# A ring of four for P, a ring of three for ternary weights, and an earlier second norm in a fused attention and MLP kernel

## The edit

- P has four buffers instead of three; exp N waits for PV N-4, and TensorE runs PV two units behind. At the first unit of a group the projection parts are issued ahead of the PV.
- The fp8 weight tiles have three buffers instead of two; the store of a tile is issued one task behind it instead of two, and its clip waits for the store three before.
- The norms of the first two x tiles of the second sequence are made at tiles 11 and 13 of the first out projection, with statistics in a tile of their own (`mvl`). The sync queue's wait for all stores of `s_x1` moves from ahead of the second sequence's transposes to ahead of one of its weight loads.
- The stores of `s_x1` are issued from the sync queue instead of GpSimd's, interleaved with the residual loads.
- In the prologue the x and weight loads go ahead of the twelve small loads of scales and biases, and the constant computed from those is made during the first stage.
- The fp8 weights lie in another order in SBUF (`w8_place`), and seven of the twelve chunks instead of four are loaded at the first tile of the last out projection.

```diff
-    pball = at("pball", 3072, BF16, W0 + 90624)
-    U0 = W0 + 98304
+    pball = at("pball", 4096, BF16, W0 + 90624)
+    U0 = W0 + 98816
-    wq8 = at("wq8", 2048, F8, U0 + 96256)
+    wq8 = at("wq8", 3072, F8, U0 + 96256)
+    w8_place = (0, 1, 2, 3, 9, 10, 11, 8, 4, 5, 6, 7)
...
# sync queue
-        for i, src in enumerate((qs_in, qb_in, ks_in, kb_in)):
-            ... (12 small loads, now behind the loads of x and of the first weight pieces)
+        def store_w8(k):
+            y.wait_ge(w8_v, k + 1)
+            y.dma_start(wtiles[k][2], wq8_(k).bitcast(U8).rearrange(
+                "p (n x) -> p n x", x=512)).then_inc(d_pst[k % 3], 16)
...
-                for i, n in enumerate((96, 80, 80)):
-                    y.wait_ge(d_x1st[i], n)
                 y.wait_ge(op_t, NT)
...
+                    if s and ptile[tt + 2] == 4:
+                        for i, n in enumerate((96, 80, 80)):
+                            y.wait_ge(d_x1st[i], n)
                     load_piece(s * 16 + ptile[tt + 2])
...
-                    if s == 1 and k >= 2:
-                        y.wait_ge(w8_v, k - 1)
-                        y.dma_start(wtiles[k - 2][2], wq8_(k - 2)...).then_inc(d_pst[k % 2], 16)
+                    if s == 1 and k >= 1:
+                        store_w8(k - 1)
...
-            for tt in range(4, NT):
-                load_xr(s * NT + tt)
+            for k in range(s * NT, (s + 1) * NT):
+                y.wait_ge(op_v, k + 1)
+                y.dma_start(s_x1[k * 128:(k + 1) * 128, :], outst(k)).then_inc(d_x1st[k % 3], 16)
+                if k % NT + 4 < NT:
+                    load_xr(k + 4)
...
# ScalarE
-                if N >= 3:
-                    a.wait_ge(pv_t, N - 2)
+                if N >= 4:
+                    a.wait_ge(pv_t, N - 3)
...
                 if s == SEQ - 1 and tt == 0:
-                    for i in range(4):
+                    for i in range(7):
                         load_w8(i)
-                if s == SEQ - 1 and tt == 4:
-                    for i in range(9, 12):
-                        load_w8(i)
-        for i in range(4, 9):
+        for i in range(7, 12):
             load_w8(i)
...
# VectorE
-            if k >= 2:
-                v.wait_ge(d_pst[k % 2], 16 * (k // 2))
+            if k >= 3:
+                v.wait_ge(d_pst[k % 3], 16 * (k // 3))
...
             for tt in range(NT):
+                if s == 0 and tt in (11, 13):
+                    ln_stats(1, (tt - 11) // 2)
                 op_stats(s, tt)
+                if s == 0 and tt in (11, 13):
+                    ln_norm(1, (tt - 11) // 2)
...
# TensorE
-            for V in range(NU + 1):
+            for V in range(NU + 2):
+                late = V >= 2 and UNITS[V - 2][2] == 0
                 if V + 2 < NU:
                     scores(s, V + 2)
-                if V:
-                    values(s, V - 1)
+                if V >= 2 and not late:
+                    values(s, V - 2)
                 for part in range(4):
                     if V - part in round_at:
                         project(s, *round_at[V - part], range(2 * part, 2 * part + 2))
+                if late:
+                    values(s, V - 2)
...
# GpSimd: the 32 stores of s_x1 are taken out, and two roots for the earlier norms added
```

More of the change, by code:

```diff
@@ L87, in build @@
     rrow = at("rrow", 768, F32, C0 + 2848)
+    mvl = at("mvl", 16, F32, C0 + 5920)
     sQ, bQ, sK, bK = [cols[:, i:i + 1] for i in range(4)]
@@ L124, in build @@
     wi16 = at("wi16", 1024, I16, U0 + 94208)
-    wq8 = at("wq8", 2048, F8, U0 + 96256)
-    lntb = at("lntb", 2048, BF16, U0 + 98304)
-    zb = at("zb", 1024, BF16, U0 + 102400)
-    sqj_ = at("sqj", 1024, BF16, U0 + 104448)
+    wq8 = at("wq8", 3072, F8, U0 + 96256)
+    lntb = at("lntb", 2048, BF16, U0 + 99328)
+    zb = at("zb", 1024, BF16, U0 + 103424)
+    sqj_ = at("sqj", 1024, BF16, U0 + 105472)
     x1b = at("x1b", 4096, F32, U0 + 77824)
@@ L173, in build @@
     wused_v, w8_v, scal_v, d_scal = S("wused_v"), S("w8_v"), S("scal_v"), S("d_scal")
-    d_pst = [S("d_pst%d" % i) for i in range(2)]
+    d_pst = [S("d_pst%d" % i) for i in range(3)]
     d_w8 = [S("d_w8%d" % i) for i in range(12)]
@@ L193, in build @@
     wslot = lambda k: wst[:, (k % 4) * 1024:(k % 4 + 1) * 1024]
-    wq8_ = lambda k: wq8[:, (k % 2) * 1024:(k % 2 + 1) * 1024]
+    wq8_ = lambda k: wq8[:, (k % 3) * 1024:(k % 3 + 1) * 1024]
     x1_ = lambda t: x1b[:, (t % 4) * 1024:(t % 4 + 1) * 1024]
@@ L197, in build @@
     zbuf = lambda R: zb[:, (R % 2) * 512:(R % 2 + 1) * 512]
-    pbuf = lambda N: pball[:, (N % 3) * 1024:(N % 3 + 1) * 1024]
+    pbuf = lambda N: pball[:, (N % 4) * 1024:(N % 4 + 1) * 1024]
     scb = lambda N: (pS, pS2)[N % 2]
@@ L289, in load_w @@
             y.dma_start(wslot(gi), wtiles[gi % 96][1]).then_inc(d_w[gi % 4], 16)
-        for i, src in enumerate((qs_in, qb_in, ks_in, kb_in)):
-            y.dma_start(small4[i:i + 1, :], src).then_inc(d_small, 16)
-            y.dma_start(cols[0:64, i:i + 1], src.transpose([1, 0])).then_inc(d_small, 16)
-            y.dma_start(cols[64:128, i:i + 1], src.transpose([1, 0])).then_inc(d_small, 16)
+        def store_w8(k):
+            y.wait_ge(w8_v, k + 1)
+            y.dma_start(wtiles[k][2], wq8_(k).bitcast(U8).rearrange(
+                "p (n x) -> p n x", x=512)).then_inc(d_pst[k % 3], 16)
         for s in range(SEQ):
@@ L301, in sync_program @@
                             load_piece(m)
-            else:
-                for i, n in enumerate((96, 80, 80)):
-                    y.wait_ge(d_x1st[i], n)
+                for i, src in enumerate((qs_in, qb_in, ks_in, kb_in)):
+                    y.dma_start(small4[i:i + 1, :], src).then_inc(d_small, 16)
+                    y.dma_start(cols[0:64, i:i + 1], src.transpose([1, 0])).then_inc(d_small, 16)
+                    y.dma_start(cols[64:128, i:i + 1], src.transpose([1, 0])).then_inc(d_small, 16)
+            else:
                 y.wait_ge(op_t, NT)
@@ L325, in sync_program @@
                         load_w(s * 96 + k + 3)
-                    if s == 1 and k >= 2:
-                        y.wait_ge(w8_v, k - 1)
-                        y.dma_start(wtiles[k - 2][2], wq8_(k - 2).bitcast(U8).rearrange(
-                            "p (n x) -> p n x", x=512)).then_inc(d_pst[k % 2], 16)
+                    if s == 1 and k >= 1:
+                        store_w8(k - 1)
                 if V - 8 in round_at:
@@ L338, in sync_program @@
                         load_xr(s * NT + i)
-                if V and group_end[V - 1] and UNITS[V - 1][0] == NP - 1:
-                    g = UNITS[V - 1][1]
+                if V >= 2 and group_end[V - 2] and UNITS[V - 2][0] == NP - 1:
+                    g = UNITS[V - 2][1]
                     if g == 0:
@@ L354, in sync_program @@
             else:
[L355 to L358, removed]
+                store_w8(95)
                 y.wait_ge(d_x1st[0], 16)
                 y.dma_start(x1_(0), s_x1[0:128, :]).then_inc(d_x1[0], 16)
-            for tt in range(4, NT):
-                load_xr(s * NT + tt)
-        y.wait_ge(d_pst[0], 16 * 48)
-        y.wait_ge(d_pst[1], 16 * 48)
+            for k in range(s * NT, (s + 1) * NT):
[3 more added lines that the diff above has]
+                    load_xr(k + 4)
         for i, n in enumerate((176, 176, 160)):
@@ L401, in load_w8 @@
         def load_w8(i):
-            a.dma_start(w8[:, i * 8192:(i + 1) * 8192].bitcast(U8),
+            o = w8_place[i] * 8192
+            a.dma_start(w8[:, o:o + 8192].bitcast(U8),
                         s_w8[:, i * 8192:(i + 1) * 8192]).then_inc(d_w8[i], 16)
-        a.wait_ge(pro_t, 1)
-        a.activation(smal[0:1, 121:122], pT[0:1, 0:1], AF.Square, scale=0.5).then_inc(pro_a, 1)
         for s in range(SEQ):
@@ L415, in act_program @@
                 square(rno(s, 0, tt))
+                if s == 0 and tt == 3:
+                    a.wait_ge(pro_t, 1)
+                    a.activation(smal[0:1, 121:122], pU[0:1, 0:1], AF.Square, scale=0.5).then_inc(pro_a, 1)
+            if s == 0:
+                a.wait_ge(mb_v, 1)
             for V in range(NU):
@@ L438, in act_program @@
                 if s == SEQ - 1 and tt == 0:
-                    a.wait_ge(d_pst[0], 16 * 48)
-                    a.wait_ge(d_pst[1], 16 * 48)
-                    for i in range(4):
+                    for i in range(3):
+                        a.wait_ge(d_pst[i], 16 * 32)
+                    for i in range(7):
                         load_w8(i)
-                if s == SEQ - 1 and tt == 4:
-                    for i in range(9, 12):
-                        load_w8(i)
-        for i in range(4, 9):
+        for i in range(7, 12):
             load_w8(i)
@@ L485, in vec_program @@
         mvk = lambda k: mv2[:, (k % 2) * 8:(k % 2) * 8 + 8]
+        mvn = lambda k: mvl[:, (k % 2) * 8:(k % 2) * 8 + 8]
         root_no = {}
@@ L491, in ln_stats @@
             v.wait_ge(d_x[k % 4], 16 * (k // 4 + 1))
```

(58 more changed lines are left out.)

## The computation

```python
def attn(x):                                   # 16 heads of 64
    q, k = split(x @ W_qk / D)                 # each normed per head, then scale and bias
    v = x @ W_v / sqrt(D)
    A = exp(q @ k.T / 64) * tril               # no maximum is subtracted
    return ((A / A.sum(-1)) @ v) @ W_out / sqrt(D)

def ffn(x):                                    # inner width 4096
    # weights: round(w / mean|w|) clipped to -1..1; activations: 8-bit by row maximum
    return bitlinear(silu(bitlinear(x, w_gate)) * bitlinear(x, w_up), w_down)

x = x + _ln(attn(_ln(x)))
x = x + _ln(ffn(_ln(x)))
```

## The kernel as it stood

| | |
|---|---|
| median of 3 runs | 2789.11 us (2784.39 to 2901.09) |
| profiled execution | 2782.54 us |
| its span on the slowest core | 2780.8 us (cores 2767.5 to 2780.8) |
| PE / DVE / ACT / POOL busy | 84% / 60% / 33% / 22% |
| DMA | 311.06 MB, mean 112 GB/s |

### One profiled run, no edit

How to read it: one execution, slowest core, us unless ns; L and a number is a source line. 1 busy time by engine, 2 the same in 40 slices (tenths; PEclk the granted TensorE clock), 3 DMA queues, 4 the chain that set the end, 5 groups by cost and what they waited for, 6 DMA issues and landing times.

```text
span 2780.8 us, 42153 instructions; the slowest of 8 cores (2767.5 to 2780.8 us)
## 1 busy us (share of the span) xinstructions
PE 2340.6 (84%) x13826; PEld 1028.7 (37%) x13826; DVE 1673.2 (60%) x2997; ACT 927.5 (33%) x1091; POOL 604.1 (22%) x605
## 2 busy tenths in 40 slices
PE   4677777786876767766669999999999999999997
PEld 1233233342332323233224444444444444444443
DVE  4666667537766666653646656656656656656654
ACT  1167778742246657664211111111111111111110
POOL 3444444324444444421300000000000000000000
PEclk9899889668888889855979999999999999999999
DMA  7655555687555555556841222222222222222211
GB/s 164 152 150 140 156 131 155 177 184 231 151 127 141 160 153 141 148 176 161 293 135 39 65 53 53 65 54 54 65 54 54 65 52 55 65 50 58 65 39 45
DMA packets 389820, 311.06 MB, mean 112 GB/s; under 512 B 315368, under 2 KB 335848, under 8 KB 388072
## 3 DMA queue, kind: packets, MB, share of 16 engines
q1 hardware_dynamic: 379816, 272.71, 38.6%
q0 software_dynamic: 8064, 23.07, 3.0%
q10 hardware_dynamic: 1728, 12.58, 1.4%
HBM read 192.94 MB, written 46.14 MB: 86 GB/s over the span
## 4 chain that ended last, share of the span: by engine, by line
PE 46%; DVE 20%; issue 11%; DMA 9%; POOL 6%; ACT 4%; SPq 3%; DVEq 1%; POOLq 0%; ACTq 0%
PE pS L817 22%; PE pU L817 20%; DMA s_w<-wq 5%; PE pT L817 4%; POOL statq L957 3%; DVE tf L661 3%; ACT pball L422 3%; DMA s_x<-outst 2%; DVE yb L699 1%; SPq L280 1%; DVE zb L518 1%; DVE mvx L639 1%; DVE statq L511 1%; POOL pball L1001 1%; POOL mv L957 1%
## 5 line engine op out<-in xcount | busy, mean ns | idle before, releaser
L817 PE MATMUL pS<-w,xqT 128*128 128x512 fp8e4 x4096 | 898.1, 380 | 48.4 <-DMA xqT<-xqb 35.0
L422 ACT ACTIVATE pball<-pS,cols 128x1024 bf16<-128x1024 f32 (+3 forms) x640 | 611.1, 986 | 212.1 <-PE pU L817 208.8
L817 PEld LDWEIGHTS pS<-w,xqT 128*128 128x128 bf16 x4096 | 399.3, 98 | 542.3 <-issue 68.9
L453 ACT ACTIVATE slb<-pS,cols 128x512 f32<-128x512 f32 x256 | 175.9, 687 | 1138.7 <-PE pS L817 1138.7
L661 DVE SCALAR_TENSOR_TENSOR tf<-pS,cols,slb 128x512 f32<-128x512 f32 x256 | 192.0, 750 | 447.8 <-ACT slb L453 436.9
L817 PE MATMUL pU<-w,tqT 128*128 128x512 fp8e4 x2048 | 448.8, 380 | 7.9 <-DMA tqT<-tqb 7.9
L817 PE MATMUL pU<-vall,pball 128*128 128x65 bf16 x4352 | 286.9, 211 | 132.4 <-POOL pball L1001 87.0
L957 POOL TENSOR_TENSOR mv<-mv,nhalf 128x1 f32<-128x1 f32 x96 | 75.0, 782 | 1235.9 <-DVE mv L695 1059.7
L957 POOL TENSOR_TENSOR statq<-statq,nhalf 128x8 f32<-128x8 f32 x128 | 246.2, 1924 | 303.8 <-DVE statq L513 295.4
L817 PEld LDWEIGHTS pU<-vall,pball 128*128 128x128 bf16 x4352 | 199.9, 107 | 302.5 <-issue 288.9
L817 PEld LDWEIGHTS pU<-w,tqT 128*128 128x128 bf16 x2048 | 200.6, 98 | 251.0 <-issue 10.5
(11 more groups left out here) (104 smaller groups left out, 1694.1 us busy)
## 6 DMA issues: line engine op xcount, KB each, us to landing
wst<-wg SPq DMA_DIRECT2D x64, 512.0 KB, 4.4
wst<-wu SPq DMA_DIRECT2D x64, 512.0 KB, 4.4
wst<-wd SPq DMA_DIRECT2D x64, 512.0 KB, 4.7
xin<-x_in SPq DMA_DIRECT2D x32, 512.0 KB, 4.4
pw<-wqk SPq DMA_DIRECT2D x32, 512.0 KB, 4.8
xres<-x_in SPq DMA_DIRECT2D x32, 512.0 KB, 7.2
s_x<-outst POOLq DMA_DIRECT2D x32, 512.0 KB, 6.7
x1b<-s_x SPq DMA_DIRECT2D x32, 512.0 KB, 4.0
```

The lines of the kernel that those rows point to most:

```text
L422: a.activation(heads(pbuf(N))[:, :, c0:512], heads(scb(N)[:])[:, :, c0:512], AF.Exp, bias=mbias, scale=1.0 / 64).then_inc(exp_a, 1)
L453: a.activation(slb[:, (n % 2) * 512:(n % 2 + 1) * 512], gub(n)[:, 0:512], AF.Silu, scale=sgate(t)).then_inc(si_a, 1)
L817: return t.matmul(out_ap, lhsT, rhs, start=start, stop=stop, tile_position=tp, skip_group_check=True)
```

## Forecast, written ahead of the run

No single engine bounds the kernel up to 1414 us, TensorE from there, so the gain is in the first half: 64 + 40 + 7 + 3 = 114 us, rounded down to 109 since some waits only change name; 2680 us, range 2640 to 2735.

## Measured

Faster: a run takes 4.0% less time than it did.

The kernel after takes 2674.72 us (median of 4 runs, 2671.22 to 2675.17) against 2786.75 us for the kernel before: a ratio of 0.9599, 95% interval 0.958 to 0.9618, so 4.0% faster. The forecast was 2680 us, range 2640 to 2735. Here and in the experiments a ratio leaves out the executions in which a group of cores ran for longer at a lower granted clock, while a median counts all, so a quotient of medians can differ from the ratio by up to 0.004.

A forecast was written before the change was run, and what follows sets the result against it.

The forecast's parts named there:

- 64 us for stores: Second sequence's attention: VectorE's wait for weight stores vanishes and the stage falls to the first attention's length, 64 us less.
- 40 us for masks: Both attentions: PV one slot later gives the mask a slot of time, 20 of some 32 us back in each, 40 in all.
- The steady pair of units gains nothing: Attention: exp N still waits for the PV that TensorE runs behind scores N; most of ScalarE's 74.2 us stay.
- The prologue gives 7 us: Prologue: twelve small transfers go ahead of x, whose first norm can't begin before 20.50 us; about 7 us to gain.
- everything follows from it: Prologue: everything follows from the first norm of x, which can't begin before 20.50 us; part of the about 7 us.
- The stage between the sequences gives 3 us net: Between the sequences: loses its norm at the end, gains a late first store, VectorE does the same work; 3 us net.
- The MLP and the way into it: From 1414 us TensorE bounds the kernel and the change touches only addresses; the way into the MLP gains 0.

## Afterwards

### Why the prediction was right: 64 us for stores, 40 us for masks, and where the terms were off

**Main cause.** The gain of 4.0% lies in the two attentions (second 512.6 to 430.1 us, first 439.9 to 416.0), and the largest single cause is the order of the weight stores in the second: changed alone it gives 59.5 us in all, where the part for PV alone gives 38.6 (2753.56 against 2792.15). Before, VectorE's clip of tile k waited for the store of tile k-2, and the sync queue issued that store only at task k: VectorE waited for it 72 times, 138.4 us in all. With the stores alone changed, the kernel took 2732.67 us against 2792.15, and the second attention 460.2 us. Issuing the store a task earlier with still only two buffers gave 2739.04 us: so of the 59.5 us the earlier issue alone brings 53, and the third buffer 6.4 on top of it. The Trainium skill (Perfetto Trace Analysis, Optimization Strategy) says that the same gap repeating on the engine that should be saturated can mean too few buffers; here VectorE's repeating wait was one for a free buffer, and the kernel with still two buffers shows that issuing the store earlier takes most of it away without one more. Whether a third buffer with the late issue would have done as much was not tried.

**"The second attention falls to the first's length, 64 us less."** Right in mechanism, and some 12 us too much in size. The forecast took the store waits to vanish and the stage to become as short as the first sequence's. With the stores alone changed it went from 512.6 to 460.2 us, 52 us less, and the first attention, with 439.3 us, stayed 21 us shorter. Two things that the forecast left out lie between them: VectorE has some 24 us more work in the second (300.5 against 276.9 us busy), and 20.5 us of store waits were left. How much of the 21 us each makes was not tried.

**"The mask gets a slot of time, 20 us in each attention."** Too small in size, and wrong in that it took this gain to be independent of the stores; this is the step that missed most. With the part for PV alone changed (four buffers for P, PV two units behind, the projection first at a group's start) the first attention lost 28 us on the slowest core (439.9 to 412.2) and 25 in the mean of the eight, but the second only 3 (512.6 to 509.4) and 9 in the mean: the waits for masks there fell from 55.0 to 25.1 us, and those for VectorE's evacuation at a group's end rose from 34.6 to 53.2. Only once VectorE was no longer held by stores did the PV part pay in the second attention: 460.2 us with the stores changed alone, 430.1 with both, 30 us. So the two parts support each other. The stores' part changes the second attention by 52 us when it is alone (512.6 to 460.2) and by 71 when it is taken back out of the finished kernel (430.1 to 501.1); by whole times, 59.5 and 76 us, the intervals are too wide to tell the two apart. The forecast's 64 and 40 came out as 52 and 54 (24 in the first attention, 30 in the second), counted with the stores first. That their sum of 104 came so near the 106 us measured in the two attentions is luck: one term was some 12 us too large, the other 14 too small.

**"The steady pair of units gains nothing, as exp N waits for the PV behind scores N."** Right. ScalarE's waits for PV went only from 74.2 to 63.4 us in the first attention. (In the second they fell from 134.7 to 69.5, and from 134.7 to 94.3 already with the stores alone changed, so part of them came from stalls behind VectorE.) With PV put one unit behind and the ring of four kept, exp N needed an earlier PV, and this wait fell to 0.2 us; the exps ran at 0.94 us a unit instead of 1.26. Yet that kernel took 2707.37 us, its ratio to the kernel before 0.9696 (0.9666 to 0.9726) where the finished one has 0.9599 (0.958 to 0.9618): the waits for masks came back (32.5 us in the first attention) and 60.0 us of waits for scores replaced those for PV. What the second slot buys is time at diagonal units and group ends, and that is worth more here than a smooth run between them: the finished kernel's attentions take 416.0 and 430.1 us, that kernel's 429.1 and 447.1.

**"The prologue gives 7 us."** Of this came 4.0 us by the start of the first attention (155.0 to 151.0), and 5.6 in the mean of the cores. x lands much earlier, as these lines of the kernel after show:

```profile
5.15 0.69 DVE L484 BATCH_NORM_STATS2 bn<-xin 128x6 f32<-128x512 f32 x1 [1.14 <-DMA xin<-x_in]
...
14.86 17.14 SPq L270 DMA_TRANSPOSE ln1a<-lntb  x2
...
33.21 5.93 PE L831 MATMUL pS<-wva,ln1a 128*128 128x512 bf16 x16 [33.21 <-DMA ln1a<-lntb]
```

The first norm begins at 5.15 us instead of 20.50, but the twelve small issues now stand between it and its transpose, which is issued at 14.86 instead of 24.09, and the transposed x is there only 18.4 us later instead of 10.5: TensorE begins at 33.21 us instead of 34.58. The DMA engines were busy for 0.91 of the stretch, as for 0.90 before, and moved the same 6.8 MB until TensorE began (33.21 us at 204 GB/s, 34.58 at 196). So the step that missed is "everything follows from it": the order of the loads changed, and the volume ahead of the first matmul did not. The other 2.7 us came within the first stage; a likely reason, not tested, is that VectorE sums the first weight pieces from 12.54 us on, in time that was idle, instead of from 28.11.

**"The stage between the sequences gives 3 us net."** Wrong, it cost 3 us (out projection 87.5 to 89.7, next stage 111.9 to 112.7; 4 in the means of the cores). The forecast let the second sequence's first norms disappear from the end of the stage and held that VectorE does the same work. But VectorE sets the pace of the out projection, one tile in 3.8 us, and each of the two norms now stands in that chain. From the kernel after:

```profile
599.34 1.20 ACT L444 ACTIVATE outst<-pU,mv 128x1024 f32<-128x1024 f32 x1 [14.35 <-DMA s_x<-outst]
...
631.95 1.21 ACT L444 ACTIVATE outst<-pU,mv 128x1024 f32<-128x1024 f32 x1 [5.19 <-DVE mv L624]
...
642.14 1.21 ACT L444 ACTIVATE outst<-pS,mv 128x1024 f32<-128x1024 f32 x1 [5.19 <-DVE mv L624]
```

At the tiles around them ScalarE waits 2.59 us for VectorE, behind a norm 5.19. The last tile so comes 5.0 us later in the stage (82.7 us behind its start instead of 77.7), and from there to TensorE's next stage it takes 7.0 us instead of 9.8. That is the 2.2 us which the out projection lost.

The stores moved to the sync queue look worse than they are. The first is issued at 592.09, 13 us after its data is ready, behind four transposes and the two waits for the weight scales, and ScalarE waits 14.35 us for a free output buffer, as shown. But the kernel before has a wait of the same kind one tile later, there with VectorE held by the round trip of the weight scales:

```profile
630.16 1.21 ACT L435 ACTIVATE outst<-pS,mv 128x1024 f32<-128x1024 f32 x1 [12.81 <-DVE mv L617]
```

By the fifth tile both kernels are level, 35.2 us behind the start of the stage before and 35.4 after. What the shared queue does hold up is the end: the tiles normed at 630 and 640 us could be transposed then, but their transposes are issued at 652.88, just behind the last store (652.41) on the same queue, and TensorE stands idle for 19.84 us until they land:

```profile
652.41 0.32 SPq L368
652.88 3.63 DMA ln1a<-lntb
```

What the stores left on GpSimd would have given here was not tried. The kernel after with its weight stores as before stood level with the kernel before that had the PV part alone (2755.25 and 2753.56 us), so by whole times prologue, norm and queues together are not to be told from nothing.

**The MLP and the way into it.** Forecast as 0; measured -1.2 us for the second out projection and +1.2 for the MLP.

### What to carry to other kernels

When an engine waits again and again for a buffer to come free, look first at where the transfer that frees it is issued in program order; here issuing it one step earlier brought 53 us, and one more buffer 6.4 on top. Before adding the gains of two parts, ask which engine sets the pace once the first is in: a wait taken off an engine that is itself held by another is mostly renamed, and comes back as a gain when the holder is freed (9 us in the mean of the cores against 30). Work moved to an earlier place on the engine that sets the pace still costs its length there. A transfer moved to another queue inherits every wait ahead of it, and what follows on that queue waits for the transfer; whether that costs anything is read from the stage as a whole, not from the longest wait.

### What the runs showed of the hardware that was not expected

The granted clock rose as waits were taken out, but not in step with the busy share. In the second attention it was 0.77 with TensorE busy 356.7 of 512.6 us, 0.81 with the stores changed alone (341.7 of 460.2), 0.86 in the finished kernel (326.4 of 430.1) and 0.88 with PV one unit behind (322.5 of 447.1; in the last two 1.4% of the records are missing). The Trainium skill (TensorE: Matmul & The Clock Gate, What's actually happening) says that the clock is set by how busy the array has been lately; the first three rows agree in their direction. The last has the higher clock in the longer stage, so the busy share of a whole stage does not say which clock it gets.

The clock is part of the gain. With the stores changed alone, where the records are complete, the same matmuls took 15.0 us less, of the 52.4 by which the stage was shorter: a wait removed here paid in idle time and also in the length of the matmuls. That the missing waits raised the clock is read from these rows; no run changed one without the other.

In the MLP, with all eight cores at work, 128 matmuls of 512 columns took 27.63 us, 216 ns each, at a granted clock of 0.99, the level of 2.4 GHz:

```profile
2600.07 27.63 PE pS L831 x128
```
